# The mean of |w| of two weight matrices: a sum over partitions, moved from GpSimd to TensorE

**Trace summary.** How to read it: one execution, slowest core, us unless ns; L and a number is a source line. 1 busy time by engine, 2 the same in 40 slices (tenths; PEclk the granted TensorE clock), 3 DMA queues, 4 the chain that set the end, 5 groups by cost and what they waited for, 6 DMA issues and landing times.

```text
span 351.4 us, 4755 instructions
## 1 busy us (share of the span) xinstructions
PE 328.1 (93%) x1519; PEld 160.5 (46%) x1519; DVE 157.1 (45%) x285; ACT 145.9 (42%) x267; POOL 113.7 (32%) x142
## 2 busy tenths in 40 slices
PE   6999979369999499999999999999999999999997
PEld 2464635155555144434454444444444444444456
DVE  1777856646985679950133342002433100434010
ACT  2287483047995067630026761004763002675000
POOL 0336342299795079999930000000000000000000
PEclk9999989859999889999999999999999999999999
DMA  7999999900000000000110000100000010000001
GB/s 205 211 199 193 255 230 222 212 10 0 2 0 0 0 3 0 0 0 30 39 53 1 0 0 13 49 30 30 0 0 0 30 60 30 2 0 0 30 32 60
DMA packets 24317, 19.58 MB, mean 56 GB/s; under 512 B 9456, under 2 KB 18160, under 8 KB 24304
## 3 DMA queue, kind: packets, MB, share of 16 engines
q1 hardware_dynamic: 23936, 19.14, 23.3%
q10 hardware_dynamic: 368, 0.27, 0.3%
HBM read 15.21 MB, written 4.19 MB: 55 GB/s over the span
## 4 chain that ended last, share of the span: by engine, by line
PE 63%; POOL 13%; issue 8%; SPq 7%; DMA 4%; DVE 3%; ACT 1%; POOLq 0%
PE ps_e L496 28%; PE ps_t L482 24%; SPq L240 4%; DMA w_raw<-in_L_ffn_w 3%; POOL w_raw L355 3%; PE ps_e L449 3%; POOL w_raw L345 3%; SPq L230 3%; PE ps_e L405 3%; POOL w_raw L348 2%; PE ps_e L507 2%; POOL x2n L317 2%; DMA ctx_sb<-in_ctx 1%; PE ps_e L396 1%; PE ps_t L424 1%
## 5 line engine op out<-in xcount | busy, mean ns | idle before, releaser
L482 PE MATMUL ps_t<-x2T,w1T 128*128 128x512 f16 (+1 forms) x512 | 114.0, 385 | 5.0 <-DVE x2T L677 4.8
L496 PE MATMUL ps_e<-w_raw 128*128 128x512 bf16 x240 | 91.0, 379 | 0.4
L496 PE MATMUL ps_e<-w_raw,scratch 128*128 128x512 bf16 x240 | 91.0, 379 | 0.0
L482 PEld LDWEIGHTS ps_t<-x2T,w1T 128*128 x512 | 50.8, 99 | 67.6 <-issue 9.8
L630 ACT ACTIVATE ps_t<-ps_t,b_col 128x512 f32<-128x512 f32 x64 | 42.5, 664 | 90.3 <-PE ps_t L482 90.2
L812 DVE SCALAR_TENSOR_TENSOR scratch<-ps_t,h_scale,w_raw 128x512 f32 (+1 forms) x64 | 44.9, 744 | 55.7 <-ACT w_raw L634 55.6
L820 DVE TENSOR_TENSOR x_sb<-ps_e,x_sb 128x512 f32 (+1 forms) x15 | 10.4, 691 | 85.7 <-PE ps_e L496 79.5
L449 PE MATMUL ps_e<-probsT,xnT 128*128 128x512 f16 x192 | 42.9, 379 | 0.1
L634 ACT ACTIVATE w_raw<-ps_t,h_scale 128x512 f32 (+1 forms) x64 | 40.2, 684 | 0.0
L496 PEld LDWEIGHTS ps_e<-w_raw 128*128 128x128 f16 x240 | 23.4, 98 | 31.3 <-POOL w_raw L355 3.9
L496 PEld LDWEIGHTS ps_e<-w_raw,scratch 128*128 128x128 f16 x240 | 23.4, 98 | 27.5
(11 more groups left out here) (72 smaller groups left out, 279.7 us busy)
## 6 DMA issues: line engine op xcount, KB each, us to landing
w_raw<-in_L_ffn_w SPq DMA_DIRECT2D x16, 512.0 KB, 11.2
x_sb<-in_x SPq DMA_DIRECT2D x4, 1024.0 KB, 8.6
out<-x_sb SPq DMA_DIRECT2D x15, 256.0 KB, 2.0
ctx_sb<-in_ctx SPq DMA_DIRECT2D x16, 128.0 KB, 4.2
b_sb<-in_L_ffn_b SPq DMA_DIRECT2D x1, 256.0 KB, 13.6
out<-x_sb SPq DMA_DIRECT2D x2, 128.0 KB, 1.7
x2n<-in_L_xattn_Wq ACTq DMA_DIRECT2D x1, 128.0 KB, 3.0
x2n<-in_L_xattn_Wk ACTq DMA_DIRECT2D x1, 128.0 KB, 3.9
```

Source lines behind the costliest of these rows:

```text
L482: mm = nc.tensor.matmul(ps_t[t][:], w1T[:, g * 4 + t, j // 2, :, j % 2], x2T[:, v, b, j], start=(v == 0 and j == 0), stop=(v == 1 and j == ...
L496: mm = nc.tensor.matmul(ps_e[t][:], part[:, k, t * P:(t + 1) * P], w2T[:, k], start=(k == 0 and part is gT_hi), stop=(k == NF - 1 and part ...
```

**Starting point.**

| what | value |
|---|---|
| time, median of 3 runs | 351.75 us (351.14 to 352.83) |
| span of the profiled execution | 351.4 us |
| TensorE (PE) busy | 328.1 us, 93% |
| VectorE (DVE) busy | 157.1 us, 45% |
| ScalarE (ACT) busy | 145.9 us, 42% |
| GpSimd (POOL) busy | 113.7 us, 32% |
| granted TensorE clock, 40 slices of 8.8 us | 8 to 9 tenths, but 5 in the slice from 70.3 to 79.1 us; 8 from 114.2 to 131.8 us |
| moments of batch 2 ready (VectorE, bn_aggr) | 56.41 us |
| attention of batch 1 ends on TensorE | 64.21 us |
| attention of batch 3 ends on TensorE | 116.08 us |
| first hidden layer ends on TensorE | 151.54 us |
| first output ends on TensorE | 180.66 us |

**Computes.**

```python
def _bit_quant(w):
    scale = jnp.maximum(jnp.mean(jnp.abs(w)), EPS)
    w_ternary = jnp.clip(jnp.round(w / scale), -1.0, 1.0)
    return w + jax.lax.stop_gradient(w_ternary - w)

# x = x + attention(layernorm(x), ctx);   then x = x + ffn(layernorm(x))
w1q, w2q = _bit_quant(w1), _bit_quant(w2)
h = jax.nn.gelu(jnp.einsum('bsd,fd->bsf', x, w1q) + b1, approximate=False)
return jnp.einsum('bsf,df->bsd', h, w2q) + b2
```

**Change tried.** The row sums of the 128 partitions are multiplied by a 128 x 128 matrix of ones, which leaves their total in every partition of one column of the PSUM bank ps_t3. VectorE reads it there. The matmul stands in step 1 behind the first of the four attention tiles, in step 3 behind the second. Since the bank is one of the four that the transposes use, the counts of reads that TensorE waits for now depend on the bank. In step 1 `quantiser_scale` now stands ahead of `scale_gelu` instead of behind it.

```diff
-        b1_rows = sb("b1_rows", [NF, P])
+        ones = sb("ones", [P, P])
+        b1_rows = ones[0:NF]
...
+        TOTAL_BANK = NT - 1
+        TOTAL_IN_STEP = (1, LAST)
+        def n_totals(b, j):
+            return sum(step < b for step in TOTAL_IN_STEP) if j == TOTAL_BANK else 0
...
-            def weight_total(m):
-                pool.wait_ge(abs_row_done, m + 1)
-                nc.gpsimd.partition_all_reduce(abs_all[:, m:m + 1], abs_row[:, m:m + 1], P,
-                                               bass.bass_isa.ReduceOp.add).then_inc(abs_all_done, 1)
...
-                if b == 1:
-                    weight_total(0)
...
-                    weight_total(1)
...
+            def weight_total(b, m):
+                pe.wait_ge(ones_done, 1)
+                pe.wait_ge(abs_row_done, m + 1)
+                pe.wait_ge(bank_read[TOTAL_BANK], n_total(b))
+                nc.tensor.matmul(ps_t[TOTAL_BANK][:, 0:1], ones[:], abs_row[:, m:m + 1], start=True,
+                                 stop=True).then_inc(total_ready, 1)
...
-                attend(b, e_free, range(X2_AFTER[b] + 1))
+                attend(b, e_free, range(TOTAL_IN_STEP.index(b) + 1 if b in TOTAL_IN_STEP else 0))
+                if b in TOTAL_IN_STEP:
+                    weight_total(b, TOTAL_IN_STEP.index(b))
+                attend(b, e_free, range(TOTAL_IN_STEP.index(b) + 1 if b in TOTAL_IN_STEP else 0, X2_AFTER[b] + 1))
...
-                dve.wait_ge(abs_all_done, m + 1)
-                nc.vector.tensor_scalar(scale[:, m:m + 1], abs_all[:, m:m + 1], 1.0 / (F * D), QUANT_EPS,
-                                        ALU.mult, ALU.max).then_inc(scale_done, 1)
-                dve.wait_ge(scale_done, m + 1)
+                dve.wait_ge(total_ready, m + 1)
+                nc.vector.tensor_scalar(scale[:, m:m + 1], ps_t[TOTAL_BANK][:, 0:1], 1.0 / (F * D), QUANT_EPS,
+                                        ALU.mult, ALU.max).then_inc(bank_read[TOTAL_BANK], 1)
+                dve.wait_ge(bank_read[TOTAL_BANK], n_total(TOTAL_IN_STEP[m]) + 1)
...
                     if b == 1 and t == 0:
+                        quantiser_scale(0)
                         scale_gelu()
-                        quantiser_scale(0)
...
+            nc.vector.memset(ones[:], 1.0).then_inc(ones_done, 1)
```

More of the change, by code:

```diff
@@ L88, in xattn_ffn @@
         abs_row = sb("abs_row", [P, 2])
-        abs_all = sb("abs_all", [P, 2])
         scale = sb("scale", [P, 2])
@@ L132, in xattn_ffn @@
         b2_added = sem("b2_added")
-        abs_all_done = sem("abs_all_done")
+        ones_done, total_ready = sem("ones_done"), sem("total_ready")
         WT_ready, b1T_ready = sem("WT_ready"), sem("b1T_ready")
@@ L148, in xattn_ffn @@
         max_done, inv_done, x2_done, y_done = sem("max_done"), sem("inv_done"), sem("x2_done"), sem("y_done")
-        abs_row_done, scale_done, inv_scale_done = sem("abs_row_done"), sem("scale_done"), sem("inv_scale_done")
+        abs_row_done, inv_scale_done = sem("abs_row_done"), sem("inv_scale_done")
         tern_done, turned_done = sem("tern_done"), sem("turned_done")
@@ L160, in xattn_ffn, with n_xn, n_probs, n_total @@
         LAST = B - 1
[L162 to L171, removed]
+        TOTAL_BANK = NT - 1
+        TOTAL_IN_STEP = (1, LAST)
+        def n_totals(b, j):
+            return sum(step < b for step in TOTAL_IN_STEP) if j == TOTAL_BANK else 0
+        def n_xn(b, j):
+            return (3 * b - 1 if b else 0) + n_totals(b, j)
+        def n_probs(b, j):
+            return n_xn(b, j) + 1
+        def n_total(b):
+            return n_probs(b, TOTAL_BANK) + 1
+        def n_x2(b, j):
+            if b < LAST:
+                return n_probs(b + 1, j) + 1 + (j == TOTAL_BANK and b + 1 in TOTAL_IN_STEP)
+            return n_after(j) + GROUPS
+        def n_after(j):
+            return n_x2(LAST - 1, j) + 1
         GROUPS = NF // 4
-        def n_hidden(b, g):
+        def n_hidden(b, g, j):
             first = isinstance(b, int) and b == 0
-            return AFTER_A + g if first else AFTER_A + GROUPS * b + 1 + g
+            return n_after(j) + g if first else n_after(j) + GROUPS * b + 1 + g
         BY_DVE = 2
@@ L411, in turn_probs @@
                 for j in range(NT):
-                    pe.wait_ge(bank_read[j], n_probs(b))
+                    pe.wait_ge(bank_read[j], n_probs(b, j))
                     for t in range(NT):
@@ L421, in turn_xn @@
                     if b:
-                        pe.wait_ge(bank_read[j], n_xn(b))
+                        pe.wait_ge(bank_read[j], n_xn(b, j))
                     for t in range(NT):
@@ L429, in turn_x2n @@
                 for j in range(ND):
-                    pe.wait_ge(bank_read[j], n_x2(b))
+                    pe.wait_ge(bank_read[j], n_x2(b, j))
                     for t in range(NT):
@@ L445, in attend @@
                             if t == 0 and n == 1:
-                                pe.wait_ge(bank_read[j], n_probs(b) + 1)
+                                pe.wait_ge(bank_read[j], n_probs(b, j) + 1)
                             if t == 0 and n == 2:
-                                pe.wait_ge(bank_read[j], n_xn(b) + 1)
+                                pe.wait_ge(bank_read[j], n_xn(b, j) + 1)
                             mm = nc.tensor.matmul(ps_e[t][:], xnT[:, u, j, t * P:(t + 1) * P], probsT[:, v, j],
@@ L478, in hidden @@
                         pe.wait_ge(turned_done, 2 * g + t // 2 + 1)
-                    pe.wait_ge(bank_read[t], n_hidden(b, g))
+                    pe.wait_ge(bank_read[t], n_hidden(b, g, t))
                     for v in range(2):
@@ L493, in output @@
                         if t == 0:
-                            pe.wait_ge(bank_read[k % 4], n_hidden(b, k // 4) + 1)
+                            pe.wait_ge(bank_read[k % 4], n_hidden(b, k // 4, k % 4) + 1)
                         for part in (gT_hi, gT_lo):
```

**Estimate beforehand.** The prediction took the attention phase to be bound twice by GpSimd, not TensorE. From 351.75 us it took 11.8 (first total) and 8.9 (second), added 0.5 for new work, and gave 331.5 us, range 329.5 to 335.5.

**Effect.** Faster: a run takes 5.5% less time than it did.

| | before | after |
|---|---|---|
| time, median | 351.75 us (351.14 to 352.83, 4 runs) | 332.98 us (331.58 to 333.36, 4 runs) |
| ratio after to before | | 0.9452, 95% interval 0.9407 to 0.9496 |
| span of the profiled execution | 351.4 us | 331.0 us |
| TensorE busy | 328.1 us, 93% | 321.3 us, 97% |
| GpSimd busy | 113.7 us, 32% | 113.0 us, 34% |

What follows compares the result with a forecast made beforehand.

Steps and rivals of the forecast that it cites:

- both gaps at the first total: Around the first all-reduce, GpSimd idles 5.84 and 7.07 us and TensorE 8.87 us; removal, slow clock included, saves 11.8 us.
- TensorE's slow clock: Behind the first total's idle time: transposes take 3.67 us instead of 1.91, and the projection an estimated 1.1 us extra.
- 4.75 us of idle time: At the second total, TensorE idles 4.75 us ahead of its first hidden layer because low_x2 comes late; this goes.
- 2.8 us of slow clock: In the first hidden layer, 2.8 of its 30.71 us are slow clock and go with the idle time.
- 1.3 us of waiting for unscaled w2: At the first output, unscaling on GpSimd costs 1.3 us; rounding some 13 us earlier takes it off the path.
- the work added on TensorE: Two one-column matmuls, some 0.2 us each, and a wait for row sums at the second: 0.5 us added in all.
- The way to a slower kernel: TensorE, waiting in order for row sums and its bank's release, stalls the attention while GpSimd's gaps stay: 353 us; slower: 0.01.

**Why the prediction was right.**

The main cause: the sum over partitions took GpSimd 0.40 us each time, but GpSimd did nothing for 5.8 us ahead of it and 7.1 us behind it. That is some 13 us, twice, in a kernel whose other engines hung on what GpSimd did next. It was not waiting for its input: the row sums of the first matrix were ready at 53.74 us, and the gap ahead of the all-reduce began at 54.87. With both sums on TensorE but the two all-reduces still carried out, their results unread, the kernel took 352.35 us, as long as before (ratio 0.9992, 0.9962 to 1.0023). There the scale was made 2.4 us earlier than in the old kernel for the first matrix and 6.5 us earlier for the second, and that gained nothing. So none of the 18.8 us is to be had without taking the instructions off GpSimd. What a late result would cost with GpSimd free of them was not run.

- Forecast: both gaps at the first total are taken out, TensorE no longer idles ahead of the transposes of xn of batch 2, and these and the projection go at the full clock, 11.8 us (its parts, 8.87, 1.76 and 1.1, give 11.7). Measured in the traces: 11.5 us in that stage. With the first total alone put back on GpSimd the kernel took 343.18 us, 10.2 more than with both on TensorE.
- The part of it that is TensorE's slow clock was forecast at 2.9 us. The granted clock from 70 to 80 us, behind 8.87 us of idle time, was 0.57 before, partly the lower level of 1.2 GHz and partly the full 2.4. With unread matmuls put through the idle time in the old kernel it was 1.00, and the stage behind shrank by 2.1 us, from 38.2 to 36.1. The clock term is real, and as a saving of its own it is 2.1 us by the traces (1.9 by the medians, between 0.6 and 2.6). In the changed kernel more of it should count, because there GpSimd too is ahead; that is argued, not shown. The Trainium skill's page "TensorE: Matmul & The Clock Gate", in its Part 1, gives the spacing of back-to-back matmuls of 512 columns as 426.7 ns at 1.2 GHz and 215.7 ns at 2.4 GHz. By that the trace agrees: before, the first matmuls of the hidden layer come every 427 ns (ten of them start from 121.66 to 125.50 us, and the granted clock from 120 to 127 us was 0.55), and later layers take 27.63 us for 128, 216 ns each.
- Forecast: at the second total 4.75 us of idle time, 2.8 us of slow clock and 1.3 us of waiting for unscaled w2, 8.9 us together (the times it names give 1.2 for the last one). Measured: 9.1 us in that stage; with the second total alone back on GpSimd 340.28 us, 7.3 more (8.9 in the profiled executions). The sum was right, but its terms are not separate savings. TensorE's stream (idle, slow clock) and GpSimd's (rounding, unscaling) ran side by side and ended within 1.3 us of each other, and from the gap ahead of the second all-reduce, at 111.5 us, to 159.3 us the old kernel's chain of waits went almost wholly through GpSimd. With the all-reduces left in and unread, TensorE began its hidden layer at 116.78 us instead of 120.83 and gained nothing by it; with the idle time filled the layer ran at the full clock and still ended only at 150.32 us instead of 151.54. What made the 7.6 us on TensorE worth having is that GpSimd moved forward as well: the rounding of w2 had started 13.2 us behind the start of TensorE's transposes of x2n of batch 2, and after the change it started 0.5 us ahead of them.
- The term that was mis-sized is the work added on TensorE, two small matmuls and a wait for row sums: forecast 0.5 us, measured 1.1. The stage around the first matmul of ones takes 0.71 us longer and the one around the second 0.40, with some 0.35 us of matmul in each. At the first, VectorE has the row sums at 53.66 us, just when TensorE is through its tile, and the last four transposes of the next set wait until VectorE has read the total out of the bank they share (0.18 us). This part depends on which engine comes first. With the second total alone back on GpSimd VectorE had the row sums 0.8 us before TensorE was through its tile, and the stage took 12.41 us, no longer than the 12.43 of the old kernel. With both all-reduces left in and unread they came at the same moment again, and it took 13.14 us, as in the changed kernel. At the second, TensorE stands 0.42 us for the row sums.
- The time came out at 332.98 us, 1.5 above the forecast of 331.5 and within 329.5 to 335.5. Of that, 0.6 is the added work and 0.3 the first stage, less 0.2 by which the second came out better: 0.7 us. The rest is within the spread of executions: the two profiled ones lie 20.4 us apart and the medians 18.8, and the old kernel's own median was 351.75 us in 4 runs and 352.73 in 19 others.
- The way to a slower kernel that the forecast named, 353 us, has two halves. The first, that TensorE would stall in order for row sums, came to 0.42 us. The second, that the gaps would stay without the all-reduce, is not so: after the change GpSimd waits nowhere without a cause between 50 and 130 us.

What the gaps are, the runs show in part. Two all-reduces in a row have one gap ahead (5.79 us) and one behind (7.20 us), and the second costs 0.46 us, so the gaps belong to the change of kind of instruction. The Trainium skill's page "GPSIMD Engine Reference", section "Instruction dispatch", says that the first call to freshly loaded code on GpSimd pays an instruction-memory load of about 6 us (5.95 measured there), which no instruction in the profile shows. By that the traces agree in size: 5.77 to 5.96 us ahead of each all-reduce that follows ordinary instructions. The second all-reduce of the old kernel, 56 us behind the first, pays it again (5.80 us). MODIFY_POOL_CONFIG instructions of 0.01 us stand at the start of each of these gaps, and no run shows what the time after them is spent on. That the gap behind is a like load for the ordinary instructions is argued, not shown, from the same entries there (at 61.1 and 117.4 us in the old kernel's trace). It is the longer one, 6.8 to 7.6 us.

**What to carry to other kernels.**

Price an instruction of GpSimd that is not an ordinary one by the start of the next ordinary instruction, not by its own bar: here 0.40 us of work held the engine for 13.3 us, and the profile calls the rest "issue" idle. Then ask who needs what that engine does next, rather than who needs the result; a few numbers summed over partitions go through a matmul with ones in 0.35 us, if a bank and a moment in TensorE's order are at hand. And where two engines' streams end close together, do not count the savings on one of them as separate terms: here the full clock in the first hidden layer, brought about alone, gave nothing.

**What was not expected of the hardware.**

A second all-reduce right behind the first costs 0.46 us against 13.3 us for the first, so if such instructions can't be avoided, gathering them in one place should pay for the passage once (shown for the same instruction twice). And the way back to ordinary instructions is not free and costs more than the way in: 6.8 to 7.6 us against 5.8 to 6.0 us, in every one of the ten pairs that the traces show.
